# Two edge stages of a graph kernel: loops written out, and three operands read where they lie in SBUF

## The chip, the cores and the metric

The kernel runs on one core of one Trainium2 chip. What is measured is the device time of one execution in microseconds (us); the times below are the median of three runs and its spread, and beside them the time of the one execution that the hardware profiler recorded.

## The reference, cut to what matters

The reference is a graph network over 3125 nodes of 256 features and 50000 edges, sorted by destination. Two parts of it work along the edges, and only these are touched here.

The first is one attention layer of eight heads of 32:

```python
h    = (x @ W.T)                                  # per node, 8 heads x 32
enc  = relu(edge_attr @ edge_W.T + edge_b)        # per edge
a    = leaky(sum(h[dst] * enc) + a_src[src] + a_dst[dst])   # per edge and head
p    = exp(a - segment_max(a))                    # over the edges of one node
out  = segment_sum(p * h[src]) / segment_sum(p)   # per node
```

The second is three layers of message passing with four heads of 64. For every edge the queries of one end are taken against the keys of the other, across heads (a 4 by 4 softmax per edge), the values are mixed by it, and a segment sum brings the messages to the nodes:

```python
scores = einsum('ehd,egd->ehg', Q[src], K[tgt]) / 8
msg    = einsum('ehg,egd->ehd', softmax(scores), V[tgt]) + E[type]
h      = ... segment_sum(msg @ Wo.T + bo, src) ...
```

The rest (layer norms, a gated linear attention, experts) is dense work over nodes and stays as it is.

## The kernel before

The edges are padded to 392 tiles of 128, which are worked on in 196 pairs. `attend0` (line 1507) is the first part, `attend1` (line 2287) the second; it is called once per layer, three times. Each is one block in which the five engines have a program of their own, all of the same form: `step(n, i, b)` is called for each pair `n`, and within it each operation belongs to pair `n + k`, where `k` is its lead or lag (`FETCH, SPREAD, ASK, WINDOW, ...`). The engines meet only through semaphores; each mark has a semaphore (`Ring.done` waits on it), and each transfer another.

What each engine does in `attend0`, for pair `n`:

- SyncE (the SP queue) issues transfers in order. In every group of four pairs: `fetch` (line 1552), which first waits until four pairs of gathered rows have landed (`hold`), copies 8 index columns from `o.pick` to a small ring `ids`, waits for a mark of TensorE, and copies 8 edge records per partition from `g.rec` to a ring `recs`; `fetch_ranks` twice; `fetch_pens` once (two transfers); and `window` in each pair, which twice reads a row number from SBUF into a register and issues the transfer of 128 node rows that begin there, into `qw_`.
- GpSimd gathers the source rows of each tile by an indirect transfer, with the column of `ids` as its index (line 1610), at most 16 pairs ahead of `multiply`.
- TensorE expands the window to the edges by a 0/1 matrix (`look`, line 1640), encodes the edge attributes (line 1630), sums over edges of one node (`total`, line 1666), and in every fourth pair transposes the records (line 1623), the scores and the maxima.
- VectorE makes the 0/1 matrices, the products, the sums per head and the running maxima; ScalarE takes the exponentials, copies from PSUM, and issues the transfers of the sums.

`attend1` has the same form with other operations. `fetch` (line 2320), for two pairs at a time, holds for gathered rows, copies 4 columns of `o.pick` to a ring `pick`, and then issues one more transfer (`spread` in layer 0, `here` in layers 1 and 2). GpSimd gathers with a column of `pick` as index (line 2375). VectorE has the largest share: a product and a reduction of 128 by 1536 per pair (lines 2491, 2497), a comparison per two pairs (line 2481), and a small softmax.

The loops are made by `ring_steps` (line 329). It writes out the first `lead` and the last few steps, and puts a hardware loop (`eng.Fori`) around the others, whose body is one turn: 48 pairs in `attend0`, 8 in `attend1`. In the body the pair is `i * slots + b`, so values waited for, and places in long tensors, are worked out in registers. `attend0` has 3 turns with 16 pairs before them (so SyncE issues its seventh to forty-second `fetch` in the loop, and six and seven on its sides). `attend1` has 22 or 23 turns. The few steps outside have constants in their place.

`o.pick` and `g.rec` lie in SBUF all through both stages and are not written in them. Line 963, in an earlier stage, is a gather that already takes its index column straight from `o.pick`.

## Time and profile before

| | us |
|---|---|
| median of 3 runs | 6378.68 (6372.73 to 6386.91) |
| the profiled execution | 6367.6 |
| its span, from first to last instruction | 6365.8 |

| engine | busy us | share of the span |
|---|---|---|
| TensorE | 4764.4 | 75% |
| VectorE | 4620.2 | 73% |
| ScalarE | 3449.0 | 54% |
| GpSimd | 3244.3 | 51% |

`attend0` lies at about 1040 to 1840 us of the span, the three layers of `attend1` at about 2630 to 3580, 3760 to 4615 and 4820 to 5695. A share over the whole span says little of any of them, so the views below are by stretch. In rows of the time line the first number is the start in us, the second the duration in us; an entry of SPq is the time in which the queue issued a transfer, not that of the transfer.

### The profile page before, as it was taken

The page shows a single profiled execution, that of the slowest core. Times are in us where ns is not written, and L with a number is a line of the kernel's source. Part 1 is how long each engine was busy: PE and PEld are TensorE (multiplying, and loading weights), DVE is VectorE, ACT ScalarE, POOL GpSimd, SP SyncE. Part 2 cuts the span into 40 slices and gives each one's busy share as a digit, 9 for nine tenths or more (in the row PEclk, how much of TensorE's full clock was granted, in tenths as well). Part 3 has the DMA queues.
Part 4 walks back from the last instruction along what each step waited for, and adds up shares of the span by engine and source line. Part 5 has one row for each costly group of instructions (what it writes and reads, how often), then busy time and mean ns, then how long its engine had stood idle before and what let it go on. Part 6 is the DMA issues. An engine that isn't in the chain of part 4 may idle for free. (4 is left out here: it accounts for less than half of the span.)

```text
span 6365.8 us, 99593 instructions
## 1 busy us (share of the span) xinstructions
PE 4764.4 (75%) x19239; PEld 3524.6 (55%) x19239; DVE 4620.2 (73%) x7803; ACT 3449.0 (54%) x11432; POOL 3244.3 (51%) x3615
## 2 busy tenths in 40 slices
PE   0116555989953997788888779999887999978947
PEld 0114444655633885566666556666655666656736
DVE  5842696766765433599999569999947999966644
ACT  0012463333321332388888539999925999974323
POOL 0037776555540110477777557777745777762000
PEclk9997776988976998899999889999988999999979
DMA  2112213888862100599999559999846999962000
GB/s 83 43 49 70 68 32 90 257 243 242 257 170 47 50 2 19 165 280 282 281 279 282 158 159 274 274 275 275 255 120 198 275 274 275 275 206 50 3 17 20
DMA packets 772652, 1062.58 MB, mean 167 GB/s; under 512 B 162417, under 2 KB 617446, under 8 KB 772222
## 3 DMA queue, kind: packets, MB, share of 16 engines
q1 hardware_dynamic: 590050, 615.65, 30.1%
q0 software_dynamic: 129056, 389.87, 23.6%
q10 hardware_dynamic: 53312, 54.60, 2.4%
q8 instruction: 66, 1.08, 0.1%
q14 instruction: 168, 1.38, 0.1%
HBM read 720.59 MB, written 337.54 MB: 166 GB/s over the span
## 5 line engine op out<-in xcount | busy, mean ns | idle before, releaser
L2375 POOL DMA_INDIRECT at_kv<-kvrows,at_pick x1176 | 1140.0, 969 | 656.4 <-issue 324.7
L2444 ACT ACTIVATE at_kv<-at_kv,at_att 128x64 f32<-128x64 f32 x4704 | 1238.2, 336 | 7.4 <-DVE at_att L2526 7.4
L2425 PE MATMUL at_pm<-at_wv,at_same 128*128 128x256 f32 x4704 | 1210.9, 380 | 0.0
L2423 PE MATMUL at_pm<-at_kv,at_same 128*128 128x320 f32 x2352 | 876.1, 454 | 246.3 <-ACT at_new L2464 224.3
L2491 DVE TENSOR_TENSOR at_qk<-at_pq,at_kv 128x1536 f32<-128x1536 f32 x588 | 1030.0, 1752 | 26.7 <-PE at_pq L2412 26.3
L2497 DVE TENSOR_REDUCE at_own<-at_qk 128x24 f32<-128x1536 f32 x588 | 1032.1, 1755 | 10.3
L2425 PEld LDWEIGHTS at_pm<-at_wv,at_same 128*128 128x128 f32 x4704 | 896.8, 191 | 249.1 <-issue 2.5
L2444 ACT ACTIVATE at_wv<-at_kv,at_att 128x64 f32<-128x64 f32 x3528 | 955.7, 335 | 0.0
L2412 PE MATMUL at_pq<-at_qw,at_here 128*128 128x256 f32 x2352 | 630.3, 392 | 134.7 <-DMA at_qw<-places 106.1
L2423 PEld LDWEIGHTS at_pm<-at_kv,at_same 128*128 128x128 f32 x2352 | 401.3, 190 | 492.8 <-issue 265.1
L2387 POOL TENSOR_TENSOR at_wv<-at_kv,at_att 128x512 f32<-128x512 f32 x588 | 620.2, 1055 | 0.0
L2412 PEld LDWEIGHTS at_pq<-at_qw,at_here 128*128 128x128 f32 x2352 | 449.8, 195 | 231.1 <-issue 171.6
L963 POOL DMA_INDIRECT first_rec<-recs,first_o_pick x392 | 398.4, 1016 | 147.4 <-issue 120.6
L2464 ACT ACTIVATE at_new<-at_pm 128x640 f32<-128x640 f32 x588 | 402.7, 685 | 118.9 <-DMA o_sums<-at_new 104.5
L1699 ACT ACTIVATE ga_enc<-ga_penc 128x512 f32<-128x512 f32 x196 | 117.0, 597 | 412.0 <-PE ga_penc L1630 412.0
L1610 POOL DMA_INDIRECT g_u<-table,ga_ids x200 | 215.2, 1076 | 189.8 <-DMA ga_ids<-first_o_pick 115.3
L1640 PE MATMUL ga_pq<-g_ut,ga_here 128*128 128x264 f32 x784 | 245.9, 442 | 65.5 <-issue 41.8
L1610 POOL DMA_INDIRECT g_ut<-table,ga_ids x192 | 202.8, 1056 | 158.3 <-DMA ga_ids<-first_o_pick 98.7
L2385 POOL TENSOR_TENSOR at_wv<-at_kv,at_att 128x128 f32<-128x128 f32 x588 | 241.2, 410 | 42.1 <-DVE at_att L2526 30.7
L1666 PE MATMUL ga_pm<-ga_prod,g_u 128*128 128x272 f32 x784 | 248.4, 443 | 6.4 <-ACT ga_new L1694 4.6
L2196 ACT ACTIVATE ex_h<-ex_p,ex_b 128x256 f32<-128x256 f32 x312 | 128.6, 466 | 223.4 <-PE ex_p L2128 223.4
L1630 PE MATMUL ga_penc<-ga_ew,ga_attr 33*128 33x256 f32 x784 | 248.3, 441 | 0.4 <-DVE ga_attr L1770 0.4
(660 smaller groups left out, 7991.1 us busy)
## 6 DMA issues: line engine op xcount, KB each, us to landing
o_sums<-at_new SPq DMA_DIRECT2D x588, 320.0 KB
at_qw<-places SPq DMA_DIRECT2D x1176, 128.0 KB
o_sums<-ga_new ACTq DMA_DIRECT2D x196, 272.0 KB
g_ut<-places SPq DMA_DIRECT2D x392, 132.0 KB
at_here<-masks SPq DMA_DIRECT2D x196, 256.0 KB
ga_spread<-o_ranks SPq DMA_DIRECT2D x98, 256.0 KB, 4.6
at_spread<-o_ranks SPq DMA_DIRECT2D x98, 256.0 KB
masks<-at_here SPq DMA_DIRECT2D x98, 256.0 KB, 5.3
```

Of the source, the lines that this page charges most:

```text
L963: pool.indirect_dma_start(out=g.rec[:, t, :], out_offset=None, in_=g.recs[:, :], in_offset=bass.IndirectOffsetOnAxis(ap=g.o0.pick[:, t:t + ...
L1610: pool.indirect_dma_start(out=srow(c)[:, t, :], out_offset=None, in_=g.table0[:, :], in_offset=bass.IndirectOffsetOnAxis(ap=ids[:, s, k:k ...
L1666: mm = pe.matmul(pm[:, t, 0:SUM0], same_[:, c // 2, c % 2 * 2 + t, :], prod[:, c, t, :], start=True, stop=True)
L2375: pool.indirect_dma_start(out=kv[:, c, t, 0:KV], out_offset=None, in_=g.kvrows[:, :], in_offset=bass.IndirectOffsetOnAxis(ap=pick[:, c // ...
L2387: pool.tensor_tensor(wv[:, c % 4, :, 1, :].rearrange("p t (s d) -> p t s d", d=DG), over(kv[:, c, :, (2 * G1 - 1) * DG:2 * G1 * DG], 2, [P ...
L2412: mm = pe.matmul(pq[c % 2][:, t, :], here[:, c // 2, k * P:(k + 1) * P], qw[:, c % 4, t, :], start=True, stop=True)
L2423: pe.matmul(p[:, 0:SUM1], picks, kv[:, c, t, 2 * G1 * DG:KV + D], start=True, stop=False)
L2425: mm = pe.matmul(p[:, DG:SUM1], picks, wv[:, c % 4, t, h, :], start=False, stop=(h == G1 - 2))
L2444: ins = act.activation(made, kv[:, c, t, (G1 + h) * DG:(G1 + h + 1) * DG], ACT.Copy, scale=att[:, c // 2 % 2, k, h:h + 1])
L2464: act.activation(new[:, c, :, :], pm[c][:, :, 0:SUM1], ACT.Copy).then_inc(e["kept"], 1)
L2491: dve.tensor_tensor(qk[:, b % 2, :, :, :, :], over(qs, 3, [P, 2, HG, G1, DG]), over(ks, 2, [P, 2, HG, G1, DG]), ALU.mult).then_inc(e["pair ...
L2497: dve.tensor_reduce(sc[:, b // 2 % 2, b % 2 * 8:b % 2 * 8 + 8, 0:G1], qk[:, b % 2, :, :, :, :].rearrange("p t h k d -> p (t h) k d"), AX, ...
```

## The change

All ten calls of `ring_steps` in the two stages become `straight_steps`, which writes out every step; `n` is then always a number, and so are the values waited for and the places in tensors. The copies of the index columns and of the edge records go, with the buffers, the semaphores, the waits for them and the `hold` waits ahead of them; the gathers take their index column from `o.pick` and the transpose its records from `g.rec`. The rest is untouched.

```diff
-def ring_steps(eng, body, total, first, last, slots=RING, lead=0):
-    lead = lead or -(-max(first, last) // slots) * slots
-    turns = (total - lead - first) // slots
-    for n in range(-first, lead):
-        body(n, 0, n)
-    with eng.Fori(0, turns) as i:
-        for b in range(lead, lead + slots):
-            body(i * slots + b, i, b)
-    for n in range(lead + turns * slots, total + last):
+def straight_steps(body, total, first, last):
+    for n in range(-first, total + last):
         body(n, 0, n)
...
 (attend0, SyncE)
-                def fetch(n, i, b):
-                    ...
-                    if not early(n, FETCH, 8):
-                        for k in range(GP):
-                            c8, turn8 = at(i, b, FETCH - 8 + k, RING0, LOOP0)
-                            hold(sp, e.dmas["srow"][c8], turn8 * 32 + 32, passed_sp)
-                    sp.dma_start(ids[:, s, :], o.pick[:, ds(first_tile, GT)]).then_inc(e.dmas["ids"][s], 16)
-                    e.done(sp, "attr_turned", q, 2, passed_sp)
-                    sp.dma_start(recs[:, s, :], g.rec[:, ds(first_tile, GT), :].rearrange("p t c -> p (t c)")).then_inc(e.dmas["recs"][s], 16)
...
-                ring_steps(sp, step, EP, FETCH, 0, LOOP0, RING0)
+                straight_steps(step, EP, SPREAD, 0)
...
 (attend0, GpSimd)
-                        pool.wait_ge(e.dmas["ids"][s], at(i, b, ASK, 8, LOOP0)[1] * 16 + 16)
                         e.done(pool, "multiplied", n + ASK, RING0)
-                        pool.sem_inc(passed)
                         for t in range(2):
-                            k = (b + ASK) % GP * 2 + t
+                            tile = 2 * (n + ASK) + t
                             pool.indirect_dma_start(out=srow(c)[:, t, :], out_offset=None, in_=g.table0[:, :],
-                                                    in_offset=bass.IndirectOffsetOnAxis(ap=ids[:, s, k:k + 1], axis=0)).then_inc(e.dmas["srow"][c], 16)
+                                                    in_offset=bass.IndirectOffsetOnAxis(ap=o.pick[:, tile:tile + 1], axis=0)).then_inc(e.dmas["srow"][c], 16)
...
 (attend0, TensorE)
-                    pe.wait_ge(e.dmas["recs"][s], at(i, b, ATTR, 8, LOOP0)[1] * 16 + 16)
...
-                    pe.transpose(pt[0:GT * 4, 0:P], recs[:, s, :], g.ident[:, :]).then_inc(e["attr_turned"], 1)
+                    pe.transpose(pt[0:GT * 4, 0:P], g.rec[:, 2 * (n + ATTR):2 * (n + ATTR) + GT, :].rearrange("p t c -> p (t c)"), g.ident[:, :]).then_inc(e["attr_turned"], 1)
...
 (attend1, SyncE)
-                    if not early(n, FETCH, RING):
-                        hold(sp, e.dmas["kv"][c], turn * 32, passed_sp)
-                        hold(sp, e.dmas["kv"][c + 1], turn * 32, passed_sp)
-                    sp.dma_start(pick[:, c // 2, :], o.pick[:, ds(first_tile, 4)]).then_inc(e.dmas["pick"][c // 2], 16)
...
 (attend1, GpSimd)
-                    pool.wait_ge(e.dmas["pick"][c // 2], turn * 16 + 16)
                     e.done(pool, "totalled", n + ASK, RING)
-                    pool.sem_inc(passed)
...
-                                                in_offset=bass.IndirectOffsetOnAxis(ap=pick[:, c // 2, c % 2 * 2 + t:c % 2 * 2 + t + 1], axis=0)
+                                                in_offset=bass.IndirectOffsetOnAxis(ap=o.pick[:, 2 * (n + ASK) + t:2 * (n + ASK) + t + 1], axis=0)
...
-                ring_steps(dve, step, EP, SHOW, 2)
+                straight_steps(step, EP, SHOW, 2)
```

## Rows read from the trace of the kernel before

**Rows 1.** Stretches; columns: length, busy us by engine, clock, DMA share, GB/s.
```profile
1120.00:1690.00 570.00, 514.45 (x1842) 339.45 (x1841) 403.77 (x977) 185.23 (x325) 304.85 (x288) 0.90 0.85 248
1696.00:1790.00 94.00, 89.63 (x339) 59.88 (x338) 72.11 (x175) 33.49 (x59) 56.36 (x50) 0.93 0.92 273
1760.00:1800.00 40.00, 38.09 (x143) 25.37 (x141) 30.79 (x76) 14.08 (x25) 25.37 (x23) 0.91 0.94 284
...
2630.00:3590.00 960.00, 798.91 (x3148) 583.75 (x3149) 896.08 (x1090) 798.47 (x3040) 671.77 (x796) 0.97 0.89 272
3730.00:4680.00 950.00, 807.83 (x3246) 603.89 (x3245) 833.87 (x1011) 806.73 (x3052) 688.25 (x817) 0.96 0.84 253
```

**Rows 2.** Time line of the SP queue in attend0: fetch in the loop.
```profile
1120.51 0.53 SPq L1559 DMA_DIRECT2D ga_ids<-first_o_pick  x1
...
1183.98 0.56 SPq L1559 DMA_DIRECT2D ga_ids<-first_o_pick  x1
...
1185.68 0.34 SPq L1567 DMA_DIRECT2D ga_spread<-o_ranks  x1
...
1292.68 0.56 SPq L1559 DMA_DIRECT2D ga_ids<-first_o_pick  x1
...
1313.23 0.58 SPq L1559 DMA_DIRECT2D ga_ids<-first_o_pick  x1
...
1696.02 0.56 SPq L1559 DMA_DIRECT2D ga_ids<-first_o_pick  x1
```

**Rows 3.** The same queue outside the loop: ahead of it, and the last fetch.
```profile
1075.40 0.54 SPq L1559 DMA_DIRECT2D ga_ids<-first_o_pick  x1
...
1076.69 0.52 SPq L1567 DMA_DIRECT2D ga_spread<-o_ranks  x1
...
1088.49 0.53 SPq L1559 DMA_DIRECT2D ga_ids<-first_o_pick  x1
...
1781.34 0.54 SPq L1559 DMA_DIRECT2D ga_ids<-first_o_pick  x1
```

**Rows 4.** Waits in attend0's loop, 1120 to 1690: total us, times, longest.
```profile
POOL g_u L1610 <- DMA ga_ids<-first_o_pick: 90.6, 18, 6.4
```

**Rows 5.** Waits in layer 1 of attend1, 3730 to 4685.
```profile
POOL at_kv L2375 <- DMA at_pick<-g_o_pick: 13.0, 1, 13.0
...
DVE at_att L2526 <- DVE at_own L2522: 8.8, 46, 0.2
```

**Rows 6.** TensorE's time line: the transpose of the records, two groups in turn.
```profile
1743.25 0.29 PE L1623 MATMUL ga_pt<-g_ident,ga_recs 128*32 128x128 f32 x1
...
1756.03 0.28 PE L1623 MATMUL ga_pt<-g_ident,ga_recs 128*32 128x128 f32 x1
```

**Rows 7.** VectorE's time line, layer 1: two in the loop, two behind it.
```profile
3999.83 0.68 DVE L2481 TENSOR_TENSOR at_same<-at_own,g_o_rank 128x512 f32<-128x512 f32 x1
...
4034.25 0.68 DVE L2481 TENSOR_TENSOR at_same<-at_own,g_o_rank 128x512 f32<-128x512 f32 x1
...
4601.82 0.68 DVE L2481 TENSOR_TENSOR at_same<-at_own,g_o_rank 128x512 f32<-128x512 f32 x1
4610.26 0.68 DVE L2481 TENSOR_TENSOR at_same<-at_own,g_o_rank 128x512 f32<-128x512 f32 x1
```

**Rows 8.** The SP queue at the start of layer 1.
```profile
3758.80 0.53 SPq L2326 DMA_DIRECT2D at_pick<-g_o_pick  x1
3759.45 0.51 SPq L2332 DMA_DIRECT2D at_here<-masks  x1
```

**Rows 9.** Groups of instructions on GpSimd: busy, mean ns, idle before, releasers.
```profile
L1610 POOL DMA_INDIRECT g_u<-table,ga_ids x200 | 215.2, 1076 | 189.8 <-DMA ga_ids<-first_o_pick 115.3 <-issue 57.0 <-DVE ga_prod L1793 17.5
L963 POOL DMA_INDIRECT first_rec<-recs,first_o_pick x392 | 398.4, 1016 | 147.4 <-issue 120.6 <-POOLq L116 22.9 <-DMA places<-rows_hp,first_o_spot 4.0
```

**Rows 10.** DMA queues, 1120 to 1280: packets, MB, share of 16 engines.
```profile
q14 instruction: 17, 0.14, 0.3%
q8 instruction: 5, 0.08, 0.2%
```

More of the change, by code:

```diff
@@ L1521, in attend0 @@
     with Room(nc, "ga") as r:
-        ids = r.sbuf("ids", [P, 2, GT], I32)
-        recs = r.sbuf("recs", [P, 2, GT * 4])
         attr = r.sbuf("attr", [GT * 4 + 1, 2, P])
@@ L1544, in attend0 @@
                          "scanned", "topped", "returned", "differed", "topped_rows", "exped", "matched", "multiplied", "totalled", "kept"],
-                 {"ids": 2, "recs": 2, "pens": 2, "spread": 4, "qw": 4, "srow": RING0, "new": 4}, RING0)
+                 {"pens": 2, "spread": 4, "qw": 4, "srow": RING0, "new": 4}, RING0)
         passed_act = r.sem("passed_act")
@@ L1551, in _ @@
             def _(sp):
-                def fetch(n, i, b):
-                    first_tile = 2 * n + 2 * FETCH if isinstance(n, int) else n * 2 + 2 * FETCH
-                    s, q = (b + FETCH) // GP % 2, group(i, b, FETCH)
-                    if not early(n, FETCH, 8):
-                        for k in range(GP):
-                            c8, turn8 = at(i, b, FETCH - 8 + k, RING0, LOOP0)
-                            hold(sp, e.dmas["srow"][c8], turn8 * 32 + 32, passed_sp)
-                    sp.dma_start(ids[:, s, :], o.pick[:, ds(first_tile, GT)]).then_inc(e.dmas["ids"][s], 16)
-                    e.done(sp, "attr_turned", q, 2, passed_sp)
-                    sp.dma_start(recs[:, s, :], g.rec[:, ds(first_tile, GT), :].rearrange("p t c -> p (t c)")).then_inc(e.dmas["recs"][s], 16)
                 def fetch_ranks(n, i, b):
@@ L1583, in step @@
                 def step(n, i, b):
-                    if exists(n, FETCH, EP) and (b + FETCH) % GP == 0:
-                        fetch(n, i, b)
                     if exists(n, SPREAD, EP) and (b + SPREAD) % 2 == 0:
@@ L1603, in step @@
                         c, turn = at(i, b, ASK, RING0, LOOP0)
-                        s = (b + ASK) // GP % 2
-                        pool.wait_ge(e.dmas["ids"][s], at(i, b, ASK, 8, LOOP0)[1] * 16 + 16)
                         e.done(pool, "multiplied", n + ASK, RING0)
-                        pool.sem_inc(passed)
                         for t in range(2):
-                            k = (b + ASK) % GP * 2 + t
+                            tile = 2 * (n + ASK) + t
                             pool.indirect_dma_start(out=srow(c)[:, t, :], out_offset=None, in_=g.table0[:, :],
-                                                    in_offset=bass.IndirectOffsetOnAxis(ap=ids[:, s, k:k + 1], axis=0)).then_inc(e.dmas["srow"][c], 16)
-                ring_steps(pool, step, EP, ASK, 0, LOOP0, RING0)
+                                                    in_offset=bass.IndirectOffsetOnAxis(ap=o.pick[:, tile:tile + 1], axis=0)).then_inc(e.dmas["srow"][c], 16)
+                straight_steps(step, EP, ASK, 0)
             @block.tensor
@@ L1683, in _ @@
                 pe.wait_ge(loaded, 16 * (GT + 1))
-                ring_steps(pe, step, EP, ATTR, ADD, LOOP0, RING0)
+                straight_steps(step, EP, ATTR, ADD)
             @block.scalar
@@ L1709, in step @@
                         act.activation(ex[:, s, :, :], diff[:, s, :, :], ACT.Exp).then_inc(e["exped"], 1)
-                ring_steps(act, step, EP, ENC, KEEP, LOOP0, RING0)
+                straight_steps(step, EP, ENC, KEEP)
                 for c in range(4):
@@ L1822, in _ @@
                 dve.memset(ew[:, :, :], 0.0).then_inc(set_up, 1)
-                ring_steps(dve, step, EP, ATTR - 1, WEIGH, LOOP0, RING0)
+                straight_steps(step, EP, ATTR - 1, WEIGH)
 def merge0(nc, g, a):
@@ L2292, in attend1 @@
     with Room(nc, f"at{l}") as r:
-        pick = r.sbuf("pick", [P, 4, 4], I32)
         kv = r.sbuf("kv", [P, RING, 2, KV + D])
@@ L2313, in attend1 @@
                          "weighted_a", "weighted_p", "totalled", "kept"],
-                 {"pick": 4, "kv": RING, "qw": 4, "spread": 2, "here": 4, "mask": 4, "new": 2})
+                 {"kv": RING, "qw": 4, "spread": 2, "here": 4, "mask": 4, "new": 2})
         passed, passed_sp, set_up = r.sem("passed"), r.sem("passed_sp"), r.sem("set_up")
@@ L2358, in step @@
                         store(n, i, b)
-                ring_steps(sp, step, EP, FETCH, STORE)
+                straight_steps(step, EP, FETCH, STORE)
                 for c in range(2):
@@ L2396, in step @@
                         weigh(n, i, b)
-                ring_steps(pool, step, EP, ASK, WEIGH)
+                straight_steps(step, EP, ASK, WEIGH)
             @block.tensor
@@ L2432, in step @@
                         total(n, i, b)
-                ring_steps(pe, step, EP, LOOK, ADD)
+                straight_steps(step, EP, LOOK, ADD)
             @block.scalar
@@ L2464, in step @@
                         act.activation(new[:, c, :, :], pm[c][:, :, 0:SUM1], ACT.Copy).then_inc(e["kept"], 1)
-                ring_steps(act, step, EP, 0, KEEP)
+                straight_steps(step, EP, 0, KEEP)
             @block.vector
```

## The prediction, made before the changed kernel was run

> **What bounds the kernel now.** I read the page first: no engine is busy over more than three quarters of the span, so the bound changes by stage, and the table of stretches was next [rows 1]. The two stages look different in it. In layers 0 and 1 of the second one VectorE is busy 896 of 960 us and 834 of 950 us, and these stretches take in its idle start and end; it is the bound there. In `attend0`'s loop no engine is: TensorE 514 of 570 us but at a granted clock of 0.90 (so at 1.2 instead of 2.4 GHz in part of it), VectorE 404, ScalarE 185, GpSimd 305, transfers at a share of 0.85. Something that these columns don't show sets the pace, and the SP queue is not among them. So its time line was read.
>
> It has one `fetch` per group of four pairs. From the seventh, 1120.51, to the forty-third, 1696.02, lie 36 groups, all of the loop: 575.5 us, 15.99 us per group [rows 2]. The first eleven take 172.17 us, 15.65 each; the twelfth, 1292.68 to 1313.23, holds the end of a turn: 20.55 us, 5 us more [rows 2]. Ahead of the loop the same steps, with the same transfers, take 1075.40 to 1088.49: 13.09 us [rows 3]. Behind the loop it is 1696.02 to 1781.34 for six groups: 14.22 us [rows 2, 3]. The kernel thus holds its own experiment on loop against written-out steps. That the queue, and not what it waits for, is slow in the loop is seen in the piece from the index copy to the next but one transfer: 1.70 us in the loop, 1.29 us outside [rows 2, 3]. That is 0.2 us per issue; a group has 14 (two copies, two of ranks, two of penalties, eight windows), 2.9 us, about the 2.6 us between 13.09 and 15.65. The windows that TensorE waits for stand behind them in the queue.
>
> GpSimd's wait for `ids` in this loop, 90.6 us for half of its slots [rows 4] and about as much for the others, is the longest that names what is removed, and I cost it at nothing: GpSimd may run 16 pairs ahead of the consumer and stops for the index copy only because it has used up the two groups that the ring holds. Its 8 gathers of 1.08 us per group [rows 9] are 8.6 us of 16.
>
> **The change, part by part, in `attend0`.** SyncE loses two transfers and five waits per group. In written-out form these two cost 1.29 us [rows 3], so the queue's own floor goes from 13.09 to 11.80 us per group. The queue then stops being the bound, and what is late next has to be found. TensorE, behind the loop, passes from one group's transpose to the next in 12.78 us [rows 6], while it is busy nearly throughout (90 of 94 us, clock 0.93) [rows 1]. Transfers: behind the loop 273 GB/s by 14.22 us are 3.88 MB per group [rows 1, 3]; the copies removed are 20 KB of it. The fastest stretch of this stage has 284 GB/s at a share of 0.94, which is 13.7 us per group; at a share of 1.00 it would be 302 GB/s and 12.8 us [rows 1]. So the new time per group lies between 12.8 (TensorE, and the transfers at their limit) and 14.2 us (as behind the loop now). I take 13.6, beside the rate that the trace has reached in this stage.
> - Loop: 36 groups by (15.99 - 13.6) = 86 us.
> - Behind it: 6 by (14.22 - 13.6) = 4 us.
> - Start: the first two calls of `fetch` stand ahead of the first window, four issues of 0.65 us: 2.6 us.
>
> Together 93 us; with the ends 64 (14.2 us, nothing else) and 126 (12.8 us).
>
> The edits beside it come at nothing. An index column read from `o.pick` with a stride instead of from a small buffer: line 963 does that, at 1016 ns against 1076 [rows 9]. The transpose reads 32 numbers in a row per partition in both forms. GpSimd now starts at once, and bursts up to 16 pairs ahead; this moves some transfers earlier and the total is the same. The waits that go had nothing behind them but the index copies and windows already counted; no wait is added.
>
> **In `attend1`.** There SyncE has time, VectorE has not, so the copies hide under it and only what VectorE loses by being in a loop counts. One turn, four groups of two pairs, takes 3999.83 to 4034.25: 34.42 us; behind the loop a group takes 8.44 us, four 33.76 [rows 7]. The difference is 0.66 us per turn, and two thirds of it stands under one name: VectorE waited 46 times for its own `reciprocal`, 8.8 us in the layer, twice per turn [rows 5]. 23 turns by 0.66 are 15.2 us for layer 1, and the same for layer 2, whose rows repeat it. The start: the first windows stand behind two index copies, 0.65 us each [rows 8], 1.3 us. The 13.0 us that GpSimd is said to wait for `at_pick` [rows 5] is nearly all the end of the stage before: the copy was issued at 3758.80, and the gather can start some 2.5 us earlier, but the first product waits for the windows too, which stand behind in the queue. I count nothing for it. So 16.5 us for each of layers 1 and 2: 33 us, with the ends 18 (the 8.8 us alone) and 33.
>
> Layer 0 has transfers at a share of 0.89 [rows 1] and one more comparison per group, and I didn't find a stretch of it undisturbed enough to take the same difference. It lies between 0 and 16.5 us; I take 7, since the same arithmetic goes but the transfers are nearer to their limit.
>
> ScalarE (807 of 950 us) and TensorE (808) stand little behind VectorE there [rows 1]; both keep ahead of a pace that rises by 2%.
>
> **Sum.** 93 + 33 + 7 = 133 us off the profiled execution's 6367.6 gives 6234.6. The median of the runs is 11 us above that execution, so 6246 for the median to be measured. The ends: 64 + 18 + 0 = 82 (6297) and 126 + 33 + 16.5 = 175 (6203).
>
> **What written-out code could cost.** The program becomes many times longer, and its instructions are fetched by transfers of their own. The loop of `attend0` is so long that it already does this: 22 packets on the two instruction queues in 160 us, ten groups, 2.2 per group [rows 10], and the SP queue's eleven groups there, 15.65 us each, leave no room beside the 14 slower issues for stalls of any size [rows 2]. The trace shows a price only where a turn ends, 5 us [rows 2].
>
> The Trainium skill, in Runtime: NRT & Kernel Launch, section Instruction fetch mechanics, says that the sequencer streams straight code and fetches the next block while it executes the current one, and that a taken branch whose target lies outside the two blocks held must wait for a fetch. By that rule, the trace agrees in both places: the stream is hidden, and the turn's end, 5 us, is not; the rule gives the same sum as above, with the ends of `attend0`'s turns among what is saved.
>
> **The rivals.**
> - *Fetches exposed (the slower side).* The place is `attend1`: its body of 8 pairs ran from what was already fetched, and now each of 588 pairs is new code, while VectorE and ScalarE have no slack and transfers are near 0.9. By 2.2 packets per four pairs that is some 320 packets. The gain is used up from 0.4 us exposed per packet (133 / 320); at 0.6 us each it is 192 - 133 = 59 us slower: 6438. For it: the 5 us at a turn's end. Against it: `attend0`'s loop, which streams under a share of 0.85 with no such stall. 0.05.
> - *Transfers bind already.* The share of 0.85 in the loop is the limit for this mix and the queue's slowness only mirrors it. Then the group falls just to the loop's undisturbed 15.2 or so: 36 by 0.8 = 29 us, and with 33 for the other stage 62: 6317. Against it: 0.92 and 273 GB/s right behind the loop [rows 1]. 0.14.
> - *TensorE alone binds.* With no window late its clock stays at 2.4 GHz, and it runs at 12.8 us per group: the 175 us end, 6203. For it: it was busy 38.1 of 40 us in the best stretch [rows 1]. Against it: that needs 302 GB/s. 0.18.
> - *Nothing moves by over 0.2%.* VectorE's gaps come from elsewhere and the queue refills its lead otherwise. 0.02.
> - The forecast, 13.2 to 14.2 us per group: 0.61.
>
> **How the numbers follow.** Predicted 6246, the likeliest case. The range goes from 6195 (the TensorE case and a little beyond) to 6325 (the transfers case); outside are the exposed fetches and the ends of the others. What can be told from no change is 0.2%, 13 us. Faster by more: 0.61 + 0.18 + 0.14 = 0.93; within 0.02; slower 0.05.
>
> **What would show it.** `attend0` shorter by 70 to 125 us and nearly all of the gain there; the SP queue's issue spacing 1.29 us less two transfers in all groups, and it waiting rather than issuing; a granted clock above 0.95 in that stretch; a transfer share of 0.93 or more; GpSimd waiting for `multiplied` instead of `ids`. In layers 1 and 2 line 2481 every 8.44 us with no 0.2 us waits at line 2526. Wrong if the stage still takes over 15 us per group, if stalls of several us appear in step with packets on the instruction queues, or if gathers from `o.pick` take clearly over 1.08 us.

## The result, and the profile after

The changed kernel takes 6157.07 us, the median of 4 runs (6150.0 to 6171.35), against 6379.35 (6372.73 to 6386.91) of the kernel before on the same chip: a ratio of 0.9654 (95% interval 0.9632 to 0.9676), 222 us less. The forecast was 133 less, 6246 with a range of 6195 to 6325, and the measured time lies below that range. The profiled execution took 6150.0 with a span of 6148.3, 217.5 below the one before.

The stretches of the kernel after, in the columns of [rows 1]: the loop of `attend0`, its end, then two of 900 and 950 us in layers 0 and 1.

```profile
1120.00:1600.00 480.00, 479.42 (x1968) 334.83 (x1968) 427.60 (x1041) 195.99 (x346) 361.61 (x309) 1.00 1.00 314
1600.00:1680.00 80.00, 78.06 (x320) 54.01 (x318) 72.08 (x174) 32.66 (x58) 40.20 (x35) 1.00 0.88 274
...
2490.00:3390.00 900.00, 778.55 (x3136) 580.19 (x3136) 855.57 (x1081) 801.13 (x3039) 656.32 (x784) 0.98 0.92 287
3560.00:4510.00 950.00, 830.32 (x3320) 618.27 (x3321) 844.33 (x1047) 814.36 (x3084) 694.08 (x823) 0.95 0.82 255
```

TensorE is now busy 479.42 of 480 us at the full clock of 2.4 GHz, and the transfers run at a share of 1.00 with 314 GB/s. The kernel before, over the same 480 us (the first row), and its matmul of the look-up there against the one after:

```profile
1120.00:1600.00 480.00, 431.49 (x1550) 284.34 (x1548) 339.85 (x820) 155.88 (x274) 256.30 (x242) 0.91 0.85 246
```

```profile
L1640 PE MATMUL ga_pq<-g_ut,ga_here 128*128 128x264 f32 x488 | 148.5, 431 | 46.8 <-issue 27.4 <-DMA g_ut<-places 19.1
```

```profile
L1614 PE MATMUL ga_pq<-g_ut,ga_here 128*128 128x264 f32 x617 | 162.7, 386 | 0.6 <-issue 0.6
```

TensorE's transpose of the records, which answers to [rows 6], and VectorE's `match`, which answers to [rows 7]:

```profile
1307.55 0.28 PE L1597 MATMUL ga_pt<-g_ident,first_rec 128*32 128x128 f32 x1
...
1319.99 0.28 PE L1597 MATMUL ga_pt<-g_ident,first_rec 128*32 128x128 f32 x1
...
3902.41 0.68 DVE L2448 TENSOR_TENSOR at_same<-at_own,g_o_rank 128x512 f32<-128x512 f32 x1
3910.85 0.68 DVE L2448 TENSOR_TENSOR at_same<-at_own,g_o_rank 128x512 f32<-128x512 f32 x1
```

A group of `attend0` takes 12.44 us there, and of the last 44 all but two take 12.43 or 12.44 (mean 12.46). Two pairs of layer 1 take 8.44. Where the 217.5 us went, with the distance of the last from the first `match` for the layers:

| part | before | after | gained | forecast |
|---|---|---|---|---|
| `attend0`, start of the last `new` | 1835.5 | 1692.9 | 142.6 | 93 |
| layer 0, 97 steps of two pairs | 902.67 | 859.58 | 43.1 | 7 |
| layer 1 | 833.74 | 818.22 | 15.5 | 16.5 |
| layer 2 | 833.97 | 822.37 | 11.6 | 16.5 |
| the rest | | | 4.7 | 0 |

Where two kernels have the same code in a layer, its times agree to 4 us in layer 0 and to 0.3 us in the others (but for layer 2 of x9). In `attend0` they don't: in six kernels with its old code (before, x8, x11, x14, x15, x16 of the experiments) the last `new` starts at 1835.5 to 1846.4 us, and in six with its new code (after, x5, x9, x12, x13, x17) at 1692.9 to 1713.3. The 142.6 us are by these two traces, the earliest of either kind.

Layer 0 asked for another explanation than its neighbours. SyncE's queue there, first one group of two pairs of the kernel before, then one of after (columns as in [rows 2]):

```profile
2902.25 0.52 SPq L2326 DMA_DIRECT2D at_pick<-g_o_pick  x1
2903.13 0.34 SPq L2329 DMA_DIRECT2D at_spread<-o_ranks  x1
2903.83 0.36 SPq L2336 DMA_DIRECT2D masks<-at_here  x1
2905.21 1.54 SPq L2343 DMA_DIRECT2D at_qw<-places  x2
2907.11 0.41 SPq L2348 DMA_DIRECT2D o_sums<-at_new  x1
2908.55 1.98 SPq L2343 DMA_DIRECT2D at_qw<-places  x2
2910.89 0.41 SPq L2348 DMA_DIRECT2D o_sums<-at_new  x1
2911.68 0.52 SPq L2326 DMA_DIRECT2D at_pick<-g_o_pick  x1
```

```profile
2909.01 0.33 SPq L2298 DMA_DIRECT2D at_spread<-o_ranks  x1
2909.45 0.37 SPq L2305 DMA_DIRECT2D masks<-at_here  x1
2910.63 1.62 SPq L2312 DMA_DIRECT2D at_qw<-places  x2
2912.37 0.38 SPq L2317 DMA_DIRECT2D o_sums<-at_new  x1
2913.58 1.86 SPq L2312 DMA_DIRECT2D at_qw<-places  x2
2915.56 0.38 SPq L2317 DMA_DIRECT2D o_sums<-at_new  x1
2917.84 0.33 SPq L2298 DMA_DIRECT2D at_spread<-o_ranks  x1
```

Before, the pieces follow each other with no stop; after, the queue pauses from 2915.94 to 2917.84. The view of waits of this queue over 2760 to 3340 us says the same: before, it has no row at all; after, it has this one (total, times, longest):

```profile
SPq L351 <- DVE at_here L2443: 113.6, 65, 2.4
```

A queue that never waits in 580 us may be what sets the pace. The view alone doesn't show it: between 1120 and 1600 us the queue has no row either, before or after, and after TensorE is busy for 479.42 of the 480 us. And VectorE looked like the bound, busy 567.93 of these 580 us before:

```profile
2760.00:3340.00 580.00, 496.78 (x1989) 364.84 (x1988) 567.93 (x684) 504.69 (x1927) 418.20 (x499) 1.00 0.92 281
```

And it had a longer instruction there, too. Line 2476 before and 2443 after (busy, mean ns):

```profile
L2476 DVE TENSOR_SCALAR at_here<-at_spread,g_lane 128x512 f32<-128x512 f32 x98 | 81.6, 833 | 4.3 <-issue 3.7 <-DMA at_spread<-o_ranks 0.6
```

```profile
L2443 DVE TENSOR_SCALAR at_here<-at_spread,g_lane 128x512 f32<-128x512 f32 x98 | 49.1, 501 | 3.7 <-issue 2.9 <-DMA at_spread<-o_ranks 0.8
```

The rows of the time line show when it is long: when it starts inside GpSimd's product of 128x512. Two engines of the kernel before:

```profile
3048.18 1.05 POOL L2387 TENSOR_TENSOR at_wv<-at_kv,at_att 128x512 f32<-128x512 f32 x1
...
3048.65 0.88 DVE L2476 TENSOR_SCALAR at_here<-at_spread,g_lane 128x512 f32<-128x512 f32 x1
```

The product ends 0.58 us after the comparison starts, and the comparison lasts 0.88. In 64 of the 98 it overlaps so, and its length is the overlap plus 0.30 us (median); after, in 6 of 98. The Trainium skill, in SBUF — State Buffer, section SBUF: two separate sides, says that VectorE (in a two-port mode, or with two SBUF inputs against a GpSimd instruction that reads SBUF) and GpSimd hold one port pair exclusively, and that whoever starts second is blocked for the whole instruction. The rows agree in that the comparison outlasts the product; but it ends 0.30 us after it, and not the 0.48 us that it takes alone, so some of its record lies beside the product. In which mode it ran no row shows. So layer 0 had two candidates: this port, worth 32.5 us (81.6 - 49.1), and SyncE's queue. The experiments below show that the port's wait was paid out of slack.

### The profile page after: what moved, and what is told of

It is laid out like the page before. It is cut to its first block and busy times, and to the rows that moved or that the text cites. A ratio compares the mean times of both kernels' runs of the same rounds, so it can differ in the third digit from the quotient of the medians.

```text
span 6148.3 us, 85727 instructions
## 1 busy us (share of the span) xinstructions
PE 4682.6 (76%) x19239; PEld 3498.5 (57%) x19239; DVE 4567.4 (74%) x7803; ACT 3442.8 (56%) x11432; POOL 3277.4 (53%) x3615
## 5 line engine op out<-in xcount | busy, mean ns | idle before, releaser
L2342 POOL DMA_INDIRECT at_kv<-kvrows,g_o_pick x1176 | 1136.2, 966 | 583.5 <-PE at_pm L2392 354.1
L2458 DVE TENSOR_TENSOR at_qk<-at_pq,at_kv 128x1536 f32<-128x1536 f32 x588 | 1028.0, 1748 | 26.5 <-PE at_pq L2379 23.1
L1585 POOL DMA_INDIRECT g_u<-table,first_o_pick x200 | 229.1, 1145 | 94.9 <-issue 52.7
L2352 POOL TENSOR_TENSOR at_wv<-at_kv,at_att 128x128 f32<-128x128 f32 x588 | 241.2, 410 | 45.2 <-DVE at_att L2493 33.8
L1585 POOL DMA_INDIRECT g_ut<-table,first_o_pick x192 | 222.7, 1160 | 73.2 <-issue 51.8
L1640 PE MATMUL ga_pm<-ga_prod,g_u 128*128 128x272 f32 x784 | 228.0, 413 | 6.2 <-ACT ga_new L1668 4.6
L1604 PE MATMUL ga_penc<-ga_ew,ga_attr 33*128 33x256 f32 x784 | 231.4, 417 | 0.4 <-DVE ga_attr L1744 0.4
L1614 PE MATMUL ga_pq<-g_ut,ga_here 128*128 128x264 f32 x784 | 217.2, 401 | 3.0 <-DVE ga_here L1695 2.4
```

Of the source, the lines that this page charges most:

```text
L1585: pool.indirect_dma_start(out=srow(c)[:, t, :], out_offset=None, in_=g.table0[:, :], in_offset=bass.IndirectOffsetOnAxis(ap=o.pick[:, tile ...
L2342: pool.indirect_dma_start(out=kv[:, c, t, 0:KV], out_offset=None, in_=g.kvrows[:, :], in_offset=bass.IndirectOffsetOnAxis(ap=o.pick[:, 2 * ...
L2352: pool.tensor_tensor(wv[:, c % 4, :, 0, D - DG:D], kv[:, c, :, (2 * G1 - 2) * DG:(2 * G1 - 1) * DG], over(att[:, c // 2 % 2, k:k + 8, G1 - ...
L2458: dve.tensor_tensor(qk[:, b % 2, :, :, :, :], over(qs, 3, [P, 2, HG, G1, DG]), over(ks, 2, [P, 2, HG, G1, DG]), ALU.mult).then_inc(e["pair ...
```

## The experiments

`attend0` is given as the mean of a group over 32 groups in the middle, the layers as the mean of two pairs (us). Each ratio is to the kernel before, with its 95% interval.

| kernel | us | ratio | group | layers 0, 1, 2 |
|---|---|---|---|---|
| before | 6379.35 | 1 | 15.98 | 9.306, 8.595, 8.598 |
| after | 6157.07 | 0.9654 (0.9632 to 0.9676) | 12.46 | 8.862, 8.435, 8.478 |
| x1 | 6252.39 | 0.9811 (0.9788 to 0.9833) | 14.27 | 8.975, 8.436, 8.479 |
| x2 | 6294.53 | 0.9874 (0.9858 to 0.9891) | 15.17 | 8.963, 8.595, 8.597 |
| x3 | 6313.42 | 0.9906 (0.9889 to 0.9922) | 14.14 | 9.292, 8.595, 8.597 |
| x4 | 6374.72 | 1.0 (0.9991 to 1.001) | 16.20 | 9.285, 8.595, 8.595 |
| x5 | 6164.12 | 0.967 (0.9653 to 0.9686) | 12.81 | 8.856, 8.435, 8.478 |
| x6 | 6147.19 | 0.9642 (0.9626 to 0.9658) | 12.43 | 8.877, 8.436, 8.479 |
| x7 | 6159.19 | 0.9669 (0.9653 to 0.9685) | 12.48 | 8.882, 8.435, 8.478 |
| x8 | 6370.58 | 0.9997 (0.9988 to 1.0007) | 16.17 | 9.301, 8.595, 8.597 |
| x9 | 6155.27 | 0.9655 (0.9639 to 0.9671) | 12.77 | 8.879, 8.435, 8.435 |
| x10 | 6221.05 | 0.9752 (0.9735 to 0.9768) | 14.01 | 8.903, 8.435, 8.478 |
| x11 | 6375.39 | 1.0001 (0.9992 to 1.0011) | 15.95 | 9.285, 8.595, 8.597 |
| x12 | 6162.57 | 0.9664 (0.9645 to 0.9683) | 12.56 | 8.897, 8.435, 8.478 |
| x13 | 6163.5 | 0.9673 (0.9656 to 0.9689) | 12.75 | 8.867, 8.435, 8.478 |
| x14 | 6332.94 | 0.9939 (0.9923 to 0.9956) | 16.12 | 8.953, 8.594, 8.597 |
| x15 | 6365.72 | 0.9992 (0.9982 to 1.0001) | | 9.301, 8.595, 8.597 |
| x16 | 6341.42 | 0.9956 (0.9939 to 0.9972) | 16.20 | 8.936, 8.596, 8.598 |
| x17 | 6267.21 | 0.9845 (0.9829 to 0.9861) | 12.58 | 9.862, 8.438, 8.481 |

**The parts of the change.** x1 is the kernel before with all ten calls written out, the copies kept:

```diff
-                ring_steps(sp, step, EP, FETCH, 0, LOOP0, RING0)
+                straight_steps(step, EP, FETCH, 0)
```

> The kernel before with all ten ring loops written out, the copies of index columns and records and their waits kept. Queue theory (in attend0 the SP queue's issue time is the bound, and in written-out form with copies it is 13.1 us per group of four pairs): attend0 falls from 15.99 to 13.1 to 13.4 us per group in the middle, some 105 us for the stage; layers 1 and 2 of attend1 fall to 8.44 us per two pairs (15 us each). Layer 0 is the open one: if its 43 us come from the loops it is at 8.86 here too and the kernel at about 6200; if they come from the copies (GpSimd waits for pick, SyncE holds) it stays near 9.2 and the kernel is near 6240. Rival (the copies and holds were what mattered, the loops little): attend0 stays above 15 us per group and the kernel above 6320.

x2 drops the copies of the index columns instead (with `ids`, `pick`, their waits and holds); GpSimd is written out, since its index column needs a number, the other loops and the copy of the records stay. So of the two copies per group of `attend0` it takes out one.

> The kernel before with the copies of the index columns (ids, pick), their waits and the holds removed and GpSimd written out, so that its gathers can read o.pick; the other four engines keep their loops, and the copy of the records stays. Queue theory: the SP queue loses one issue of 0.85 us and the hold waits per group, attend0 goes from 15.65 to about 14.8 us per group with the ends of turns kept, some 30 us; layers 1 and 2 stay at 8.60 us. Layer 0: 8.9 us (some 35 us less) if the copies and GpSimd's late start make VectorE's comparison run into GpSimd's products, 9.2 to 9.3 if VectorE's own loop does. So 6310 to 6350. Rival (copies and holds mattered): attend0 close to 12.3 us per group, kernel near 6200.

x3 writes out SyncE's steps of `attend0` alone, x4 the four other engines' there and not SyncE's.

> The kernel before with one change: SyncE's steps of attend0 written out, copies kept, the four other engines in their loops. Queue theory: nearly all of what written-out code gives in attend0 comes by this engine: 13.1 to 13.6 us per group, 85 to 105 us for the stage, kernel 6275 to 6295, attend1 unchanged. Rival (loop arithmetic on TensorE, VectorE, ScalarE matters as much, or transfers bind): at most a third of that, above 6340.

> The complement: in attend0 all engines written out but SyncE, copies kept. Queue theory: attend0 stays at 15.5 to 16 us per group, at most 10 us gained at ends of turns, kernel 6365 to 6380. Rival: 60 us or more gained.

In `attend0` SyncE's loop alone carries what the writing-out is worth: the stage's last `new` starts 61 us earlier in x3 (1774.4) and not at all earlier in x4 (1846.3); in x1 it starts 55.5 earlier (1780.0). With the loops written out, the two copies and what hung on them are then worth 87 us more (1780.0 to 1692.9). x2, where one copy goes and the loops stay, starts it 24 us earlier (1811.6). The two copies weren't taken out together with the loops in place, so 56 + 24 = 80 of 143 isn't a sum of parts. By the group, x1 gives 1.71 us and x2 0.81 us for its one copy; if the other is worth as much (an estimate), that makes 3.33 of the 3.52 us.

The direction of x1 and x3 was forecast rightly, their size was not: 13.1 to 13.4 and 13.1 to 13.6 us per group were expected, 14.27 and 14.14 measured. The expected values stand on the 13.09 us of [rows 3]. In x1's trace the queue also takes 12.97 to 13.24 us for each of its first undisturbed groups and 14.29 on the mean in the middle, while its view of waits names 2.0 us in 480. So its own pieces are longer there, and what lengthens them stays open. x2 fell outside its range as well (6310 to 6350), on the fast side, though `attend0` gained less than forecast.

**The price of an issue.** x10 is the changed kernel, in which the two copies per group of `attend0` are issued again, into buffers that nothing reads, with no hold and no wait of another engine for them.

```diff
+                    for name, to, what in (("idle_ids", idle_ids, o.pick[:, first_tile:first_tile + GT]),
+                                           ("idle_recs", idle_recs, g.rec[:, first_tile:first_tile + GT, :].rearrange("p t c -> p (t c)"))):
+                        sp.dma_start(to[:, s, :], what).then_inc(e.dmas[name][s], 16)
```

> The changed kernel; in attend0 SyncE issues the two copies per group again, into buffers that nobody reads and with no hold, no wait of GpSimd or TensorE on them. It tells the issue time of the copies from the waits that hung on them. Issue theory: the queue's floor is back at 13.1 us per group, above TensorE's 12.43, so TensorE runs dry, its clock falls at times, and a group takes about 14.2 us as in the kernel with copies kept: 75 us more, about 6230. Rival (the holds for gathered rows and GpSimd's waits were the cost): 12.43 us per group and 6157.

A group takes 14.01 us, nearly x1's 14.27. So it is the queue's time for the copies that costs, not the holds, nor GpSimd waiting for the columns. The stretch 1120 to 1600 of x10:

```profile
1120.00:1600.00 480.00, 453.57 (x1755) 307.77 (x1753) 383.76 (x930) 175.17 (x310) 318.89 (x274) 0.95 0.95 281
```

The two issues took 1.14 us in its time line (means of 0.53 and 0.61) and cost 1.6 us per group. The queue's view of waits names 4.8 us in these 480, so the group's length is the queue's own time, and the rest is in its other pieces: the transfer of the ranks, for example, twice per group, was issued in 0.54 us on the mean and in 0.40 without the copies. TensorE runs dry beside it: it was busy 453.57 us for 34.3 groups, 13.2 us each, at a granted clock of 0.95, where it needs 12.42 at 1.00 (479.42 by 38.6 groups).

**What binds `attend0` now.** x6 is the changed kernel, which fetches one window per pair and not two (the second tile's own window is left out); x7 encodes one tile per pair, and ScalarE reads it for both (the second encoding is left out).

```diff
-                    for t in range(2):
+                    for t in range(1):
                         v = sp.value_load(...)
```

```diff
-                    for t in range(2):
-                        mm = pe.matmul(penc[:, t, :], attr[:, s, :], ew[:, (b + ENC) % GP * 2 + t, :], start=True, stop=True)
+                    mm = pe.matmul(penc[:, 0, :], attr[:, s, :], ew[:, (b + ENC) % GP * 2, :], start=True, stop=True)
```

> The changed kernel; in attend0 each pair fetches one window instead of two and TensorE uses it for both tiles (this changes what is computed): 0.54 of 3.86 MB less per group of four pairs, and 4 issues less on the SP queue. If TensorE binds at 12.43 us per group: unchanged, kernel at 6150 to 6160, transfers at 270 GB/s. If transfers bind (share 1.00 now): 10.7 us per group, or what TensorE allows below 12.43, and 40 us or more less.

> The changed kernel; in attend0 TensorE encodes the attributes of one tile of each pair and ScalarE reads it for both (this changes what is computed): a sixth less of TensorE's matmuls, transfers as they are. If TensorE alone binds: 12.43 less 4 x 0.5 us, 10.5 us per group, 90 us less, which needs 365 GB/s. If the transfers are at their limit as well (share 1.00, 314 GB/s): 12.2 to 12.4 us per group and at most 10 us less.

The first row is x6, the second x7:

```profile
1120.00:1600.00 480.00, 480.00 (x1972) 335.56 (x1970) 428.76 (x1044) 196.75 (x348) 362.76 (x309) 1.00 0.91 271
```

```profile
1120.00:1600.00 480.00, 443.20 (x1633) 281.78 (x1631) 419.04 (x1025) 193.16 (x342) 367.81 (x305) 0.95 0.99 311
```

The queue's view of waits in x6, over the same stretch:

```profile
SPq L351 <- PE ga_pq L1614: 201.1, 154, 2.1
```

Fewer bytes (271 GB/s at 0.91) and a queue that waits for TensorE 201 of 480 us leave the group at 12.43: TensorE binds. Less work for TensorE (x7) leaves it at 12.48 on the mean, with a share of 0.99 and 311 GB/s. Something else stands right behind TensorE, and x7 doesn't tell which: the transfers are at their limit by the share, but SyncE's queue waits only 1.7 us of these 480 too. A run with less work for TensorE and fewer issues at equal bytes would tell; there is none.

**Layer 0: the port.** Five runs were spent on the theory that the comparison's waits for GpSimd set the layer's pace. x5 (the changed kernel, comparison one place earlier, ahead of `match`), x12 and x13 (the changed kernel, GpSimd's products held at even or odd steps until VectorE has scored) were to bring the overlap back; x8 (before, GpSimd's loop of `attend1` alone written out) was to remove it, and x11 (before) gives the comparison two SBUF tensors (the first cut is of x13, the second of x11):

```diff
+                    if first_layer and n % 2 == 1 and n < EP:
+                        e.done(pool, "scored", n)
```

```diff
-dve.tensor_scalar(here[:, c // 2, :], spread[:, c // 2 % 2, :], g.lane[:, :], None, ALU.is_equal)
+dve.tensor_tensor(here[:, c // 2, :], spread[:, c // 2 % 2, :], g.lane[:, :].to_broadcast([P, 4 * P]), ALU.is_equal)
```

> The changed kernel, with VectorE's comparison `show` of layer 0 put one place earlier in its order (ahead of `match`, some 0.6 us sooner), nothing else. Overlap theory (the comparison cannot run beside GpSimd's products and waits for their end, and layer 0 gained because GpSimd now ends 0.3 us before it): it starts inside GpSimd's product of 128 by 512 again, its mean goes from 501 ns to 700 ns or more, and layer 0 from 8.86 to 9.05 us or more per two pairs: 20 us or more, kernel near 6180. Rival (layer 0 gained from VectorE's own loop or from transfers): the comparison stays at 0.5 us and layer 0 at 8.86.

> The kernel before with one change: GpSimd's steps of attend1 written out, copies kept. Overlap theory (GpSimd in its loop starts each pair's gathers 0.1 to 0.3 us later, and its product then ends after VectorE's comparison has begun): the comparison's mean falls from 833 to 500 to 600 ns and layer 0 from 9.31 to about 8.97 us per two pairs, 30 us; layers 1 and 2 unchanged at 8.60. Rival (VectorE's loop, or the copies, are the cause): layer 0 stays above 9.2 and the kernel at 6365 or more.

> The kernel before; VectorE's comparison of layer 0 written with two tensor operands (the node number of the partition spread by a stride of 0) instead of one tensor and a scalar; same result. Theory (only the one-operand form has to wait for GpSimd's product; `match`, which has two, takes 680 ns always): it takes 0.68 us each time, never more, mean 0.68 instead of 0.83, and layer 0 falls from 9.31 to about 9.15 us per two pairs, 15 us, kernel about 6360. Rival (any VectorE instruction there waits): mean stays at 0.8 or more with values up to 1.7 us, kernel unchanged or slower.

> The changed kernel; in layer 0 GpSimd's two products of every second pair wait for VectorE's reduction of the odd pair, so that the long one (1.05 us) begins about 0.3 us before VectorE's comparison. Overlap theory: the comparison lasts until 0.3 us after the product's end, about 1.05 us instead of 0.50, and layer 0 goes from 8.86 to about 9.4 us per two pairs, 50 us more, kernel about 6210. Rival (the comparison's length had another cause and only went with the phase): 0.50 us and 8.86 us as before, unless GpSimd itself becomes late, which its waits would show.

> As the kernel with products held, but the wait sits one step earlier in GpSimd's order (the products of the first pair after each softmax, at odd steps), which is the one that runs just ahead of VectorE's comparison; the former wait was for something already done. Overlap theory: GpSimd's long product now begins about 0.2 us before the comparison, which lasts until 0.3 us after its end: mean 1.1 us instead of 0.50, and layer 0 goes from 8.86 to 9.4 us per two pairs, some 55 us more, kernel near 6215. Rival (the length only goes with something else, or GpSimd cannot be late without other cost): comparison at 0.5 us; or layer 0 longer with the comparison still at 0.5 us and VectorE waiting on others.

All five missed. In x5, x12 and x13 the comparison stayed at 499 to 506 ns with 7 to 13 overlaps in 98 (GpSimd's steps moved along with VectorE's, or the wait didn't bind; which of the two wasn't looked into). x8 left it at 809 ns and 61 overlaps. In x11 it waited too, up to 2.04 us (overlap plus 0.56), 851 ns on the mean. The relation to the product held in all of them; that it costs time was not shown by any.

x14 (before, as x8, and the copies and holds of `attend1` gone) found what matters, though not why:

> The kernel before with GpSimd's steps of attend1 written out (which alone changed nothing) and the index copies, holds and waits of attend1 removed; attend0 untouched, all other loops kept. If the copies set when GpSimd runs against VectorE: comparison at 0.50 to 0.55 us on the mean, layer 0 from 9.31 to 8.96 us per two pairs, layers 1 and 2 at 8.60, kernel 30 to 35 us less, 6342. If layer 0's gain needed attend0's or the loops' change: above 9.2, kernel 6370 or more.

It is 38 us faster, layer 0 at 8.953, 21 overlaps. x15 then took the overlap away and kept the copies: before, with GpSimd's large product for one tile of the two.

```diff
-                    pool.tensor_tensor(wv[:, c % 4, :, 1, :]...
+                    pool.tensor_tensor(wv[:, c % 4, 0:T, 1, :]...   # T = 1 in layer 0
```

> The kernel before, with one thing changed: in layer 0 GpSimd's large product takes one tile of the pair and not both, 128x256 instead of 128x512; the other tile's part of that product is left out (set to zero once). Loops, copies and waits stay. Theory: the comparison of layer 0 (VectorE, 128x512) lasts as long as it overlaps that product plus 0.30 us, and 0.48 us otherwise; before, it starts about 0.4 us into a product of 1.05 us. With a product of about 0.55 us the overlap is at most some 0.15 us: the comparison comes to 0.48 to 0.52 us on average (833 ns before), layer 0 to 8.95 to 9.02 us per two pairs (9.306 before), the kernel some 30 to 35 us shorter: about 6345. Layers 1 and 2 stay at 8.595 and 8.598. Rival: the length follows from something else in the old order, such as SyncE's copies or their transfers reaching SBUF at that moment; then it stays at 0.75 us or more with the copies in place, layer 0 at 9.2 or more, and the time within 12 us of before.

```profile
L2480 DVE TENSOR_SCALAR at_here<-at_spread,g_lane 128x512 f32<-128x512 f32 x98 | 58.9, 601 | 4.7 <-issue 3.6 <-DMA at_spread<-o_ranks 1.1
```

```profile
2760.00:3340.00 580.00, 505.39 (x1991) 375.75 (x1992) 554.00 (x684) 505.57 (x1932) 365.59 (x499) 0.97 0.92 281
```

The comparison lost 232 ns, as the theory had it, VectorE came down from 567.9 to 554.0 us busy in this stretch, and the layer stayed at 9.301: the port explains the length of the comparison and not the pace of the layer. The rival had the pace right and the comparison wrong.

**Layer 0: the queue.** x16 is the kernel before with SyncE's loop of `attend1` alone written out, copies kept; x17 the changed kernel with four idle issues per two pairs in layer 0.

```diff
+                        for k in range(4):
+                            if first_tile:
+                                sp.wait_ge(e.dmas["idle"][k], first_tile // 4 * 16)
+                            sp.dma_start(idle[:, k, :], o.pick[:, first_tile:first_tile + 4]).then_inc(e.dmas["idle"][k], 16)
```

> The kernel before, with SyncE's steps of `attend1` alone written out; copies, holds, waits and the other nine loops stay. Theory: SyncE's queue sets the pace of layer 0. Between 2760 and 3340 us of the kernel before it waits for nothing at all, while in the changed kernel it waits 113.6 us of the same stretch for the comparison; its issues are slower in the loop. Written out it falls below VectorE's own need, with the copies in place: layer 0 goes from 9.306 to 8.95 to 9.03 us per two pairs, SyncE waits again (50 us or more of 580), and the comparison, which has slack no more, comes to 0.50 to 0.60 us; layers 1 and 2 stay at 8.595. The kernel is 27 to 35 us shorter: about 6345. Rival A: VectorE's comparison overlapping GpSimd's product set the pace, by way of the copy that each gather waits for; the copies stay, so layer 0 stays at 9.2 or more and the time within 10 us of before. Rival B: the other engines' loops: the same.

> The changed kernel, with four more issues of SyncE per two pairs in layer 0: copies of four index columns each into a buffer that nothing reads; no engine but SyncE waits for them (it does, one group later, for the one before). Theory: what counts is the queue's own time. It waits 1.75 us of 8.86 per two pairs now; four issues of 0.55 to 0.65 us are 2.2 to 2.6, so its need becomes 9.3 to 9.7 and layer 0 goes from 8.862 to 9.3 to 9.7 us per two pairs, 43 to 82 us on the kernel: about 6220, and the queue waits for next to nothing. Rival: layer 0 is bound by VectorE's instructions and the order between VectorE and GpSimd, which these copies don't touch: 8.86 to 8.95, the time within 10 us of the changed kernel.

SyncE's waits in 2760 to 3340 us of x16, and its comparison; then the comparison and two issues of x17, whose queue has no wait in that stretch:

```profile
SPq L364 <- DVE at_here L2482: 75.8, 65, 2.2
```

```profile
L2482 DVE TENSOR_SCALAR at_here<-at_spread,g_lane 128x512 f32<-128x512 f32 x98 | 49.9, 510 | 4.5 <-issue 3.6 <-DMA at_spread<-o_ranks 0.9
```

```profile
L2448 DVE TENSOR_SCALAR at_here<-at_spread,g_lane 128x512 f32<-128x512 f32 x98 | 80.5, 821 | 10.9 <-issue 6.8 <-DMA at_spread<-o_ranks 4.0
```

```profile
2906.83 2.42 SPq L2301 DMA_DIRECT2D at_idle<-g_o_pick  x4
...
2917.14 2.52 SPq L2301 DMA_DIRECT2D at_idle<-g_o_pick  x4
```

That settles layer 0 from both sides. With copies, holds and nine loops in place, a faster queue takes layer 0 to 8.936 and the queue waits again. With four issues more the changed kernel's layer 0 goes to 9.862, beyond the 9.3 to 9.7 expected (and the kernel to 6267, not 6220), and the long comparisons are back (72 overlaps). The other kernels fit: the queue waits 0.7 us in this stretch in x15 (9.301), 33.8 in x14 (8.953) and 72.7 in x1 (8.975).

It was the run and not the view that decided. In layer 1 the queue of the kernel before hardly waits either, in 3800 to 4400 us of its trace (first row); x16 made it wait there too (second row), and the layer stayed at 8.596.

```profile
SPq L358 <- ACT at_new L2464: 1.0, 3, 0.4
```

```profile
SPq L364 <- ACT at_new L2470: 57.1, 69, 1.8
```
 The long comparison is a companion of the slow queue: when windows come late, VectorE's comparison falls into GpSimd's product (that order is my reading; that the two come and go together is what the runs show).

**A variant.** x9 writes out the loops of all other stages over pairs as well.

> The changed kernel with the loops over pairs of the dense stages (normalisation statistics, mix, the gated attention, the last experts) written out as well: 13 pairs each, ten calls of pair_steps. Theory: a loop costs where an engine in it has no slack; in these stages the pairs are 15 to 60 us long and bound by one engine's work, so 0 to 3 us per stage at the turns, 0 to 15 us in all, kernel 6142 to 6157. Rival (loop arithmetic or branches delay these stages as they did the edge stages, 2 to 3%): 30 us or more.

It can't be told from the changed kernel. None of the versions can be told apart from it on the faster side; x6, which leaves work out, has the lowest median, and its interval overlaps.

## Why the prediction was wrong, by its steps

- *The queue sets the pace of `attend0`, and is freed*: right in that it set the pace (x3, x4, x10), and TensorE does now (x6). But the queue was to be seen "waiting rather than issuing", with a floor of 11.80 us against TensorE's 12.8; the view names no wait of it in 1120 to 1600 us. So no slack of it is shown, and the 11.80, like the 13.09 behind it, was read where its pieces are shorter than in the middle. GpSimd's waits for `ids` [rows 4] and the holds were worth little: with the issues alone put back, x10 has 14.01 of x1's 14.27 us.
- *The value 13.6 us per group*: wrong, and the largest error. Measured 12.46: 36 groups by 1.14 and 6 by 1.17 are 48 us of the 84.5 missed. The case that came true stood among the rivals, "TensorE alone binds", with 0.18. The choice rested on the rate that the transfers had reached, 284 GB/s [rows 1], taken as near what they can do; but that rate was what a slow queue had asked of them. They sustained 314 GB/s at a share of 1.00.
- *The floor of 12.8*: for TensorE it was read from one pair of rows [rows 6], which held a small gap; the same trace has groups of 12.43. For the transfers it was 302 GB/s, and they reached 314.
- *How near TensorE was to binding*: TensorE was busy 431.49 us for 30.0 groups before, 14.4 us each, and 12.42 now. So of the 3.5 us by which a group was longer, 2 stood in TensorE's busy time, in rows at the lower clock (431 against 386 ns), and made it look nearer to its limit than it was. The prediction named the clock and worked nothing out from it. That the lower clock itself made the groups longer isn't shown: the queue, which had no wait, set their length.
- *Layer 0 at 7 us*: the step that failed in kind; measured 43.1. It rests on "There SyncE has time, VectorE has not", which was never looked up and is wrong for this layer: the queue waits for nothing in 580 us, and x16 and x17 show that it set the pace. The arithmetic of `attend0` held there as well: without one issue, and 0.2 to 0.4 us faster at each piece in the rows above, the queue needs about 7.1 us of a step (8.86 less 1.75 of waits, an estimate) instead of 9.3, below VectorE's 8.86.
- *Layers 1 and 2 at 15.2 each*: right for layer 1, 15.5, and it is the loops (x2 to x1: 8.595 to 8.436), not the copies, and neither SyncE's loop (x16: 8.596) nor GpSimd's (x8: 8.595). The 0.2 us waits of [rows 5] are gone after, as forecast; per turn they are 0.38 of the 0.66 us, under three fifths and not the two thirds of the prediction. Layer 2 gave 11.6: a step of 8.78 instead of 8.44 in every eighth. It is gone in x9, whose code in `attend1` is the same. The start's 1.3 us each is within the 4.7 of the rest.
- *Gathers from `o.pick` at no cost*: they took 1145 ns against 1076 in `attend0`, clearly over the 1.08 us that was to be a sign of being wrong, with the transfers now at a share of 1.00. TensorE, which binds, doesn't wait for them; whether the place or the traffic makes them longer wasn't tested.
- *Fetches exposed*: not by several us, and nothing that the sum would notice. The page's queue rows are now these:

```profile
q8 instruction: 149, 2.44, 0.2%
q14 instruction: 327, 2.68, 0.1%
```

476 packets, and in layer 1 steps that keep 8.44 us to 0.01. This is as the Trainium skill has it (Runtime: NRT & Kernel Launch, Instruction fetch mechanics): straight code streams. Layer 2 has a small exception. Each of its twelve long steps loses its 0.34 us at the same place, ahead of VectorE's product (L2458), and behind each the trace has a packet on q14 1.6 to 3.1 us later. That is 4 us in all. It may have to do with the fetching of VectorE's code, but layer 1 has packets at the same spacing without the loss, and no run showed the cause.

## What to carry to other kernels

Ask of every issuing queue in every stage whether it ever waits. One that never does is a suspect, even beside an engine that is busy 98%, for busy time holds port waits that cost nothing while there is slack. It is no more than a suspect: of three such stages here the queue bound two before the change (`attend0` and layer 0), in layer 1 it didn't, and in `attend0` after the change it has no wait and TensorE binds. A run that makes the queue alone faster (x3, x16), and one that makes it alone slower (x10, x17), decide. Take floors from the best of many repeats, and not a rate that a slow issuer produced as the limit of the transfers. Where operands come late to TensorE, judge its need by its busy time at a granted clock of 1.00 (12.42 us per group here), and not by its busy time at 0.91 (14.4).

## What was unexpected of the hardware

In a register loop SyncE's issue cost about 0.2 us more than in straight code, enough to bind two stages; in layer 1 the loops of the engines other than SyncE and GpSimd cost 0.16 us per two pairs. The transfers sustained 314 GB/s at a share of 1.00 for 480 us. A VectorE comparison of 128x512 with one tensor operand (0.48 us alone) that starts inside a GpSimd product ends 0.29 to 0.33 us after it (median of each kernel). Why TensorE's waits came in groups of 14 to 20 us between groups of 12.43 before, and not evenly, stays open.
